# Transposed attention scores of the first key tile on two row tiles of the array

**Profiler page.** How to read it: one execution, slowest core, us unless ns; L and a number is a source line. 1 busy time by engine, 2 the same in 40 slices (tenths; PEclk the granted TensorE clock), 3 DMA queues, 4 the chain that set the end, 5 groups by cost and what they waited for, 6 DMA issues and landing times.

```text
span 963.6 us, 19830 instructions
## 1 busy us (share of the span) xinstructions
PE 897.6 (93%) x5339; PEld 701.0 (73%) x5339; DVE 783.0 (81%) x1754; ACT 530.3 (55%) x878; POOL 564.0 (59%) x649
## 2 busy tenths in 40 slices
PE   3787389999999999999999999999999999999998
PEld 2565267777777677787887887887887887878886
DVE  4886578888988998789789889788888888888664
ACT  0344246565556556765565565665565555656554
POOL 6120535555555556767657657666666667657665
PEclk9999689999999999999999999999999999999999
DMA  9100033333333333234433433433433434434431
GB/s 348 72 0 1 6 57 50 50 48 50 46 48 47 47 50 70 85 121 125 136 114 117 147 107 119 147 109 120 146 110 121 141 106 127 140 98 136 142 128 59
DMA packets 65743, 93.76 MB, mean 97 GB/s; under 512 B 11228, under 2 KB 30824, under 8 KB 65416
## 3 DMA queue, kind: packets, MB, share of 16 engines
q1 hardware_dynamic: 65672, 93.00, 34.9%
HBM read 77.15 MB, written 3.15 MB: 83 GB/s over the span
## 4 chain that ended last, share of the span: by engine, by line
PE 71%; DVE 13%; issue 5%; POOL 5%; ACT 3%; DMA 1%; DVEq 1%; SPq 1%; POOLq 0%; ACTq 0%
PE PS L807 5%; PE PS L808 5%; PE PS L809 5%; PE PT L807 5%; PE PT L809 5%; PE PT L808 5%; PE PB L1195 4%; PE PB L1198 4%; PE PB L1196 4%; PE PS L972 4%; PE PB L1010 3%; PE PT L995 3%; DVE BUF L1726 3%; PE PT L997 2%; PE PB L1024 1%
## 5 line engine op out<-in xcount | busy, mean ns | idle before, releaser
L1726 DVE TENSOR_TENSOR BUF<-PS,CWB 128x512 f32<-128x512 f32 x256 | 175.3, 685 | 78.3 <-ACT PS L740 70.7
L740 ACT ACTIVATE PS<-PS 128x512 f32<-128x512 f32 x256 | 149.0, 582 | 103.2 <-PE PS L809 102.1
L1422 DVE TENSOR_REDUCE MX<-PS 128x2 f32<-128x512 f32 (+1 forms) x192 | 129.8, 685 | 17.0 <-PE PS L974 8.6
L1734 DVE TENSOR_TENSOR BUF<-BUF,PT 128x512 f32<-128x512 f32 x192 | 132.0, 687 | 9.8
L534 POOL TENSOR_TENSOR WL<-BUF,WH 128x512 fp32r<-128x512 f32 x64 | 83.0, 1298 | 62.9 <-ACT WH L750 62.7
L807 PE MATMUL PS<-YHI,GUH 128*128 (+1 forms) x264 | 104.0, 394 | 6.9 <-DVE BUF L1734 6.9
L534 POOL TENSOR_TENSOR PRX<-BUF,PRX 128x512 fp32r<-128x512 f32 x64 | 83.0, 1298 | 45.6 <-ACT PRX L750 45.4
L534 POOL TENSOR_TENSOR HID<-VP,HID 128x512 fp32r<-128x512 f32 x64 | 82.9, 1296 | 42.2 <-ACT HID L750 41.4
L656 ACT ACTIVATE BUF<-PT 128x1536 f32<-128x1536 f32 x64 | 93.0, 1453 | 26.6 <-PE PT L997 26.2
L534 POOL TENSOR_TENSOR PRY<-BUF,PRY 128x512 fp32r<-128x512 f32 x64 | 83.1, 1299 | 40.8 <-ACT PRY L750 40.8
L808 PE MATMUL PS<-YLO,GUH 128*128 (+1 forms) x264 | 103.5, 392 | 0.0
(11 more groups left out here) (346 smaller groups left out, 2263.5 us busy)
## 6 DMA issues: line engine op xcount, KB each, us to landing
CWB<-CWD SPq DMA_DIRECT2D x512, 128.0 KB, 2.8
YLO<-HL SPq DMA_DIRECT2D x96, 48.0 KB
YLO<-YHI SPq DMA_DIRECT2D x96, 48.0 KB
GUW<-gu SPq DMA_DIRECT2D x1, 4224.0 KB, 16.2
WD<-wd SPq DMA_DIRECT2D x1, 2112.0 KB, 21.9
X<-x SPq DMA_DIRECT2D x4, 512.0 KB, 5.7
out<-X SPq DMA_DIRECT2D x8, 256.0 KB, 2.8
YHI<-HL SPq DMA_DIRECT2D x32, 48.0 KB
```

Of the source, the lines that this page charges most:

```text
L740: s.activation(EG[u % 3], EG[u % 3], ACT.Silu).then_inc(e_silu, 1)
L1422: v.tensor_reduce(MX[:, col:col + 512 // k], PS[:, bank * 512:(bank + 1) * 512].rearrange("p (j k) -> p j k", k=k), AX.X, ALU.max).then_in ...
L1726: v.tensor_tensor(SIL[u % 2], EG[u % 3], CW[u % SLOTS], ALU.mult).then_inc(e_act, 1)
L1734: v.tensor_tensor(PRF[u % 4], SIL[u % 2], EU[u % 3], ALU.mult).then_inc(e_prod, 1)
```

**Starting point.**

| | before |
|---|---|
| median of 3 runs | 965.16 us (964.96 to 966.05) |
| the profiled execution's own time | 965.35 us |
| its span | 963.6 us |
| PE busy over the span | 897.6 us (93%) |
| DVE busy over the span | 783.0 us (81%) |
| L995, first and last start | 129.1 and 387.8 us, 256 matmuls |
| L995, median duration of one | 282 ns |

**Reference program.**

```python
q = split_heads(x @ Wq) + pos[None, None]        # 16 heads of 8
k = split_heads(x @ Wk) + pos[None, None]
v = split_heads(x @ Wv)
scores = jnp.einsum('bhqd,bhkd->bhqk', q, k) * DIM_K ** (-0.5)
scores = jnp.where(causal_mask[None, None], m_inf, scores)
attn = jax.nn.softmax(scores, axis=-1)
out = jnp.einsum('bhqk,bhkd->bhqd', attn, v)     # 16 sequences of 256 rows
```

**Change tried.** The four matmuls of the first key tile use half of the rows each: heads 0 and 1 the rows 0 to 63, heads 2 and 3 the rows 64 to 127. The order of the heads becomes 0, 2, 1, 3, so that consecutive matmuls lie on different row tiles and write different PSUM banks. The rows left out of each product held zeros in KM. L997 keeps all 128 rows.

```diff
                 q = Q2[gr % 2]
-                for j in range(4):
-                    mm(PT[:, j * 256:(j + 1) * 256], KM[gr][:, j * 256:j * 256 + 128], q, start=True, stop=True)
+                for j in (0, 2, 1, 3):
+                    rows = slice(j // 2 * 64, j // 2 * 64 + 64)
+                    mm(PT[:, j * 256:(j + 1) * 256], KM[gr][rows, j * 256:j * 256 + 128], q[rows, :],
+                       start=True, stop=True, tile_position=(j // 2 * 64, 0))
                 for j in range(4):
                     ins = mm(PT[:, 1024 + j * 128:1152 + j * 128], KM[gr][:, j * 256 + 128:j * 256 + 256],
                              q[:, 128:256], start=True, stop=True)
```

**Outcome.** The kernel now needs 1.1% more time.

The changed kernel took 975.81 us (median of four, 973.29 to 978.19) beside 965.23 us before. The ratio is 1.0106 with a 95% interval of 1.0086 to 1.0127, so it is slower by about 1%. The profiled execution took 973.43 us, with a span of 971.7 us against 963.6: 8.1 us more.

What follows compares the result with a forecast made beforehand. TensorE was taken to bound the attention stage. Per group, +0.33 us of switches less 0.24 to 0.08 us won gave +0.09 to +0.25 us, times 64 +6 to +16 us; +7 us was taken, 972 us, range 957 to 981.

Steps and rivals of the forecast that it cites:

- strongest way to the other side: Row tiles don't stop the array or loads overlap streaming, so switches cost little: about 956 us; chance of faster 0.27.
- That TensorE sets the stage's pace: Attention stage: TensorE busy 250.0 of 255 us, so most of its gain or loss per group reaches the end.
- The gain, at most 0.24 us with full overlap: Four matmuls of L995: 0.48 us could shrink to about 0.24 us if two row tiles stream side by side.
- the weight loads would limit this: First key tile's matmuls: if half-height loads keep the full-width pitch of 0.10 us and don't overlap, only 0.08 us is won.
- Leaving the shape, 0.20 us: After the tiled block: going back costs about 0.20 us, read from L972 behind the column-tiled L1014.
- Entering it, 0.13 us: Ahead of the tiled block: entry costs about 0.13 us, from L1010's 0.57 us against twice L1014's 0.22.
- The share that VectorE would absorb: Attention stage: where VectorE ends the wait, part of TensorE's added +6 to +16 us is absorbed; no size given.
- +7 us: Whole kernel: the slowdown taken from a range of +6 to +16 us on TensorE; chance of slower 0.62.

**Why the prediction was right in direction, and which terms were off.**

The prediction was 972 us, slower, as the sum of a gain from streaming two row tiles side by side and a larger cost of two more changes of the array's shape per group. Measured were 975.81 us against 965.23, and the direction and the mechanism held. The main cause of the outcome is that each group enters and leaves the row-tiled shape once, at about 0.20 and 0.19 us, to save 0.25 us of streaming: +0.14 us a group, in 64 groups. This is shown by the run in which only one of the four matmuls of the first key tile lay on a row tile: with a quarter of the tiled work and the same two switches it took 988.81 us, 23.1 us over the kernel before. So the prediction's strongest way to the other side, that a row tile hardly stops the array and the kernel ends near 956 us, is ruled out.

- That TensorE sets the stage's pace: right. The eight matmuls of a group added 1.02 us to the chain of waits instead of 0.88, 64 x 0.14 = 9.0 us in all, and the profiled execution's span grew by 8.1 us. All of it lies in the attention stage; its last matmul of this kind started 8.0 us later (396.2 instead of 388.2 us).
- The gain, at most 0.24 us with full overlap: right, and slightly more. Two pairs of streams take about 0.23 us in place of 0.48, as the run with all four tiled matmuls on one half shows: there they added 0.66 us instead of 0.43. The prediction had left open whether the weight loads would limit this and leave only 0.08 us; they don't: the second pair's loads begin 0.10 us behind the first pair's (233.29 against 233.19 us) and its matmuls 0.22 us behind (233.41).
- Leaving the shape, 0.20 us, read off a full matmul behind the column-tiled value products: right. It was 0.19 us, on the four matmuls of the second key tile (0.59 instead of 0.40), and again on the three full matmuls behind the single tiled one (0.55 instead of 0.36).
- Entering it, 0.13 us: this is the term that was mis-sized. It was taken from the column-tiled value matmuls, as 0.57 - 2 x 0.22 us, and measured about 0.20 us. The reading supposed that twice the columns add twice the time, which the full matmuls don't bear out (256 columns added 0.12 us each, 128 columns 0.10 us). It also came from a shape with shorter weight loads, 0.11 us each against 0.18 us for the half-height ones; which of the two made it short no run decided. With 0.20 us the sum for full overlap is 0.33 + 0.07 - 0.25 = +0.15 us a group instead of +0.09, which is the measured 0.14 within rounding. At both edges the next weight load begins only 0.07 us before the recorded end of the last matmul of the other shape, where within one shape it begins 0.27 to 0.28 us before. The Trainium skill, "TensorEngine Tiling (Array Packing)", section "Key Properties", says that a change of tiling mode drains the engine; the trace agrees, with the weight-load path idle 0.17 us ahead of the first tiled load although nothing was awaited.
- The share that VectorE would absorb: small, as was assumed. 8.1 of 9.0 us arrived. That VectorE took the 0.9 us isn't shown; a rounding of 0.01 us a group is already 0.6 us.
- That +7 us came so near to the 8.1 us is partly luck. Full overlap gave +6 us, and what was put on top of it stood for overlap that might be lost, while in fact nothing of the overlap was lost and the entry was dearer.
- What the prediction didn't have: two of four executions took 978.19 us at a mean clock of 0.978, the others 973.3 to 973.4 us at 0.986. In the kernel with all eight matmuls tiled and a wait among them, the trace of such an execution shows the granted clock at 0.50 (1.2 GHz) until past 140 us, where it is back at 1.00 (2.4 GHz) from 130 us otherwise. Ahead of that, from 110 to 125 us, both kernels run at half clock. The median of 975.81 thus holds about 2.4 us of this. That the changed kernel's two longer executions had the same late return is argued from their like clock and extra time, since neither was profiled.

The alternating order of the heads, part of the change, is worth nothing either way: with full-height matmuls in that order the kernel took 965.90 us beside 965.72, and with the tiled ones in plain order 973.99 us, where the changed kernel takes 973.3 to 973.4 at like clock.

**What to carry to other kernels.**

Price a row-tiled block by its edges first: here about 0.4 us for entering and leaving, against 0.12 us saved per pair of 256-column streams laid side by side, so by this estimate a block needs more than three such pairs (0.39 / 0.12) before it pays, and this one had two. Look in the trace for a neighbour that already runs tiled, and read what the first full matmul behind it costs; that reading came within 0.01 us here, while the reading for the entry, taken as a difference of two groups, was 0.07 us short. Lengthening the tiled block inside one pair of edges is the other lever: with all eight matmuls tiled the loss shrank by 0.04 us a group although two of them had to wait for the other half's use of their PSUM bank. What it gives without that wait was not measured.

**What the runs showed of the hardware.**

- Changing to a row-tiled shape cost about 0.20 us and going back 0.19 us, in three kernels, whether one or four matmuls lay between; back to transposes, with eight between, it was 0.13 us.
- These costs go with the length of the weight load that can no longer be hidden: 0.18 us for the first tiled matmuls (cost 0.20), 0.19 us for the full ones behind (cost 0.19) and 0.14 us for the transposes (cost 0.13). At each of these edges the load began 0.07 us before the recorded end of the last matmul ahead. That the load is the whole of the cost is a reading; no run changed the load alone.
- Two row tiles of 64 rows stream fully side by side, and the order of issue doesn't matter: heads 0, 1, 2, 3 (two on one half, then two on the other) added the same 0.43 us as 0, 2, 1, 3, and all four on one half 0.66 us. The Trainium skill, "TensorE: Matmul & The Clock Gate", section "The mechanism", says that matmuls start strictly in program order; by the records of the kernel with the heads in a row, two start together at 228.93 us and two later, which doesn't fit that, since the first two in program order lay on the same half, and on one half two don't start together (229.13 and 229.35 us with all four there). The measurement decides.
- The rise of the granted clock from 0.50 to 1.00 (1.2 to 2.4 GHz) came more than 10 us late in the profiled execution of the kernel with all eight matmuls tiled, though TensorE was busy 4.80 of the 5 us ahead of 130 us, against 4.86 in the kernel before. By the mean clock (0.979) two more of its four executions had it too, and it cost 4.7 us (975.4 against 970.7 us). By the mean clock (0.978) so had two of four of the changed kernel and one of four with a single tiled matmul, but none of the kernel with the heads in a row, of the one with all four on one half, or of the kernel before (20 executions in two sets, 0.982 or more). What the return depends on stays open.
